# Four one-hot buffers and later joins in the first half of a graph layer

### What is the reference?

```python
NUM_USERS, NUM_ITEMS, NNZ, LATENT, MINI, N_LAYERS = 6250, 12500, 250000, 64, 16, 3

def _propagate(all_emb, rows, cols, vals):
    acc = all_emb
    x = all_emb
    for _ in range(N_LAYERS):
        x = segment_sum(vals[:, None] * x[cols], rows, num_segments=NUM_USERS + NUM_ITEMS)
        acc = acc + x
    return acc / (N_LAYERS + 1)

light = _propagate(concat([emb_user, emb_item]), graph_rows, graph_cols, graph_vals)
mm = _propagate(concat([mm_emb_user, mm_emb_item]), graph_rows, graph_cols, graph_vals)
users_emb = light[:6250][users] + upsample(mm[:6250][users])
items_emb = light[6250:] + upsample(mm[6250:])
return sigmoid(users_emb @ items_emb.T + bias_user[users] + bias_item.T)
```

### What does the change do?

The one-hot buffers become four: two in the ring as before, two in the head of `new`, which is idle then. Layers two and three use all eight PSUM banks as four slots of a pair and join pair d-4 before the one-hots of pair d; the first layer uses six banks as three slots, joins pair d-3, and keeps banks 6 and 7 for the look-ups. The look-ups of the first layer are done two chunks after each pair, from two buffers of run numbers, with their one-hots built four chunks at a time. The refill of the message ring moves to the step before the first join into it. The clearing of `new` waits until the last pair of the half is joined.

```diff
+AHEAD = [3, 4, 4]
+SLOT = [[0, 1, 2, 0, 1, 2, 0, 1]] + 2 * [[0, 1, 2, 3, 0, 1, 2, 3]]
+SINCE = [[next(b for b in range(1, 9) if of[(d - b) % 8] == of[d]) for d in range(8)] for of in SLOT]
...
-        hot = [ring[:, 2048 + s * 1024:3072 + s * 1024].bitcast(BF16).rearrange("p (k e) -> p k e", k=2) for s in range(2)]
+        hot = [of[:, a:a + 1024].bitcast(BF16).rearrange("p (k e) -> p k e", k=2)
+               for of, a in ((ring, 2048), (ring, 3072), (new, 0), (new, 1024))]
...
-        runs_r = ring[:, 8304:8816].bitcast(BF16)
+        runs_r = [ring[:, a:a + 512].bitcast(BF16) for a in (8304, 9856)]
...
+                pool.wait_ge(s_marked, layer + 1)
                 pool.memset(new[:, :], 0.0).then_inc(s_clean, 1)
...
-                            if not (first and d < 2):
-                                join(i * 8 + (layer * DUOS + d + 1), (d + 6) % 8)
+                            if not (first and d < AHEAD[layer]):
+                                join(i * 8 + (layer * DUOS + d + 5 - AHEAD[layer]), (d - AHEAD[layer]) % 8)
...
-                                last = nc.vector.tensor_scalar(hot[d % 2][:, k, :], idx[j // 2][:, j % 2 * 2 * CHUNK:(j % 2 + 1) * 2 * CHUNK],
+                                last = nc.vector.tensor_scalar(hot[d % 4][:, k, :], idx[j // 2][:, j % 2 * 2 * CHUNK:(j % 2 + 1) * 2 * CHUNK],
...
-                            if j == 1:
+                            if j == AHEAD[layer] - 1:
...
-                            if layer == 0 and j == 2 and not (final and h == 1):
-                                run_hots(i * 32 + 16 * (h + 2), i * 2 + (h + 1))
+                            if layer == 0 and j % 2 == 0 and not (final and h == 1):
+                                run_hots(i + h, 1 - h, j // 2)
...
-                            pe.wait_ge(s_added, i * 8 + (layer * DUOS + d + 1))
+                            pe.wait_ge(s_added, i * 8 + (layer * DUOS + d + 5 - SINCE[layer][d]))
+                        bank = SLOT[layer][d] * 2 + n % 2
...
-                        if layer == 0 and n % 8 == 7 and not (final and n == 15):
-                            look_up(i + n // 8, 1 - n // 8)
+                        if layer == 0 and n % 2 == 1 and not (final and n >= 8):
+                            if n % 4 == 1:
+                                at_r = look_half(i + n // 8, 1 - n // 8, n // 4 % 2)
+                            look_up(i + n // 8, 1 - n // 8, n // 2 % 4, at_r)
```

More of the change, by code:

```diff
@@ L323, in build @@
         s_idx = [sem(f"s_idx{b}") for b in range(2)]
-        s_drow = sem("s_drow")
+        s_drow = [sem(f"s_drow{h}") for h in range(2)]
         s_rhot = sem("s_rhot")
@@ L507, in _ @@
                         if layer == 0:
-                            sp.wait_ge(s_rhot, i * 2 + (h + 1))
+                            sp.wait_ge(s_rhot, i * 4 + (2 * h + 2))
                             sp.sem_inc(s_sppace, 1)
-                            sp.dma_start(runs_r, runs_d[0:1, bass.ds(i * (16 * P) + (CH0 + h * 8) * P, 8 * P)].broadcast_to([P, 8 * P])).then_inc(s_drow, 16)
+                            sp.dma_start(runs_r[h], runs_d[0:1, bass.ds(i * (16 * P) + (CH0 + h * 8) * P, 8 * P)].broadcast_to([P, 8 * P])).then_inc(s_drow[h], 16)
                         for b in range(2):
@@ L645, in _ @@
                         if n % 2 == 0:
-                            act.wait_ge(s_added, i * 8 + (layer * DUOS + n // 2 + 3))
+                            act.wait_ge(s_added, i * 8 + (layer * DUOS + n // 2 + 5))
                         for b in range(BLOCK):
@@ L1116, in _ @@
             dve.sem_inc(s_hots, 4)
-            dve.sem_inc(s_rhot, 1)
+            dve.sem_inc(s_rhot, 4)
             dve.sem_inc(s_found, 2)
-            dve.sem_inc(s_sent, 2)
+            dve.sem_inc(s_sent, 4)
             dve.sem_inc(s_msg, 16)
-            dve.sem_inc(s_added, 2)
+            dve.sem_inc(s_added, 4)
             dve.sem_inc(s_unit, 2)
@@ L1162, in join, with run_hots @@
                     dve.wait_ge(s_sent, sent)
-                    sums = psum[:, d % 2 * 2:d % 2 * 2 + 2, :].rearrange("p s (a e x f) -> p (s a) e f x", a=2, e=2, x=2)
+                    sums = psum[:, SLOT[layer][d] * 2:SLOT[layer][d] * 2 + 2, :].rearrange("p s (a e x f) -> p (s a) e f x", a=2, e=2, x=2)
                     nc.vector.tensor_reduce(msg_sums[:, d, :, :].rearrange("p a (e f) -> p a e f", f=F), sums, AX.X, ALU.add).then_inc(s_added, 1)
[L1166 to L1170, removed]
+                def run_hots(i, h, part, first=False):
+                    if part == 0:
+                        dve.wait_ge(s_drow[h], i * 16 + 16)
+                    if not first:
+                        dve.wait_ge(s_looked, i * 4 + (2 * h + part - 1))
+                    at = slice(part * 4 * P, (part + 1) * 4 * P)
                     for k in range(2):
-                        last = nc.vector.tensor_scalar(rhot[:, k, :], runs_r, lane_f[:, k:k + 1], None, ALU.is_equal)
+                        last = nc.vector.tensor_scalar(rhot[:, k, at], runs_r[h][:, at], lane_f[:, k:k + 1], None, ALU.is_equal)
                     last.then_inc(s_rhot, 1)
                 def place(i, h):
-                    dve.wait_ge(s_looked, i * 2 + (h + 1))
-                    nc.vector.tensor_reduce(found[:, h, :], psum[:, 4 + h, 0:8 * PARTS].rearrange("p (c x) -> p c x", x=PARTS),
+                    dve.wait_ge(s_looked, i * 4 + (2 * h + 2))
+                    nc.vector.tensor_reduce(found[:, h, :], psum[:, 6 + h, 0:8 * PARTS].rearrange("p (c x) -> p c x", x=PARTS),
                                             AX.X, ALU.add).then_inc(s_found, 1)
@@ L1202, in send @@
                             dve.wait_ge(s_sent, i * 8 + (layer * DUOS + d + 1))
-                            if not (first and d < 2):
-                                join(i * 8 + (layer * DUOS + d + 1), (d + 6) % 8)
+                            if not (first and d < AHEAD[layer]):
+                                join(i * 8 + (layer * DUOS + d + 5 - AHEAD[layer]), (d - AHEAD[layer]) % 8)
                             if j % 2 == 0:
                                 dve.wait_ge(s_idx[j // 2], i * 32 + (layer * BODIES * 2 + h + 1) * 16)
+                            if first and d == 2:
+                                dve.wait_ge(s_taken, layer * SPLITS + 2)
                             for k in range(2):
-                                last = nc.vector.tensor_scalar(hot[d % 2][:, k, :], idx[j // 2][:, j % 2 * 2 * CHUNK:(j % 2 + 1) * 2 * CHUNK],
+                                last = nc.vector.tensor_scalar(hot[d % 4][:, k, :], idx[j // 2][:, j % 2 * 2 * CHUNK:(j % 2 + 1) * 2 * CHUNK],
                                                                lane_f[:, k:k + 1], None, ALU.is_equal)
                             last.then_inc(s_hots, 1)
-                            if j == 1:
+                            if j == AHEAD[layer] - 1:
                                 if layer == 0:
@@ L1216, in send @@
                                 take(layer, d)
-                            if layer == 0 and j == 2 and not (final and h == 1):
-                                run_hots(i * 32 + 16 * (h + 2), i * 2 + (h + 1))
+                            if layer == 0 and j % 2 == 0 and not (final and h == 1):
+                                run_hots(i + h, 1 - h, j // 2)
                 if layer == 0:
-                    run_hots(16, None)
+                    for part in range(2):
+                        run_hots(0, 0, part, True)
                     send(0, True)
@@ L1229, in _ @@
                         send(i, False)
-                for d in range(2):
-                    join((layer + 1) * DUOS + d + 1, 6 + d)
+                for d in range(8 - AHEAD[layer], 8):
+                    join((layer + 1) * DUOS - 8 + d + 5, d)
                 def prepare(i, s):
@@ L1416, in supers, with look_up, look_half @@
                         max_val=(SUPERS - 1) * 2 * PARTS, skip_runtime_bounds_check_because="the chip clamps each above")[1]
[L1418 to L1424, removed]
-                        for k in range(2):
-                            last = pe.matmul(psum[:, 4 + h, m * PARTS:(m + 1) * PARTS], rhot[:, k, m * P:(m + 1) * P],
-                                             dflat[:, bass.ds(at_d[m % 4] + k * PARTS, PARTS)], start=(k == 0), stop=(k == 1))
-                    last.then_inc(s_looked, 1)
+                def look_up(i, h, part, at_d):
+                    for m in range(2):
+                        for k in range(2):
+                            c = part * 2 + m
+                            last = pe.matmul(psum[:, 6 + h, c * PARTS:(c + 1) * PARTS], rhot[:, k, c * P:(c + 1) * P],
+                                             dflat[:, bass.ds(at_d[part % 2 * 2 + m] + k * PARTS, PARTS)], start=(k == 0), stop=(k == 1))
+                    if part % 2 == 1:
+                        last.then_inc(s_looked, 1)
+                def look_half(i, h, half):
```

(20 more changed lines are left out.)

### What did one profiled run look like?

The page is one execution under the profiler, slowest core; times in us unless marked ns, Lnnn a source line. Parts: engine busy times, 40 slices in busy tenths (PEclk is TensorE's granted clock), DMA queues, the critical chain, the costliest instruction groups (busy, mean ns, idle before and its releaser), DMA issues.

```text
span 7040.5 us, 177039 instructions
## 1 busy us (share of the span) xinstructions
PE 4418.9 (63%) x58024; PEld 3979.1 (57%) x58262; DVE 5256.3 (75%) x7879; ACT 4121.2 (59%) x10170; POOL 2358.3 (33%) x2110
## 2 busy tenths in 40 slices
PE   5301111156676666998666666699956666659997
PEld 4200111056566556997555555599855555559992
DVE  9999999965555555999555555599965555559997
ACT  0155555244444445998545555599955555559986
POOL 0144332044444444000555555500045555550000
PEclk9755555567777777999777777799977777779998
DMA  9400000044444445664444444466534444446669
GB/s 342 187 0 0 0 0 0 6 124 144 140 142 141 141 142 138 160 160 125 135 136 135 140 135 146 141 159 159 138 130 142 138 139 142 145 140 156 159 168 311
DMA packets 740584, 931.06 MB, mean 132 GB/s; under 512 B 68989, under 2 KB 585886, under 8 KB 740144
## 3 DMA queue, kind: packets, MB, share of 16 engines
q1 hardware_dynamic: 647552, 675.42, 34.4%
q0 software_dynamic: 92672, 254.01, 10.0%
q10 hardware_dynamic: 304, 1.00, 0.1%
HBM read 539.05 MB, written 391.19 MB: 132 GB/s over the span
## 4 chain that ended last, share of the span: by engine, by line
DVE 30%; PE 27%; issue 23%; another core or an unknown queue 13%; DMA 2%; ACT 1%; DVEq 1%; POOL 0%; SPq 0%; POOLq 0%; ACTq 0%
PE psum L1479 9%; DVE ring L1208 9%; PE psum L1442 7%; PE psum L1473 5%; DVE ring L1164 4%; PE psum L1444 4%; DVE store L972 3%; DVE store L970 3%; DVE total L807 2%; DVE store L990 2%; DVE store L991 2%; DMA out<-new 1%; PE psum L1426 1%; PE psum L1347 1%
## 5 line engine op out<-in xcount | busy, mean ns | idle before, releaser
L649 ACT ACTIVATE ring<-ring 128x64 f32<-128x64 f32 x7680 | 1920.1, 335 | 1852.0 <-DVE ring L1164 1159.5
L725 POOL DMA_INDIRECT posts<-ring x1920 | 1940.3, 1011 | 3164.0 <-ACT ring L649 2693.1
L1442 PE MATMUL psum<-store,ring 128*128 x15360 | 2259.9, 264 | 1020.4 <-DVE ring L1208 585.7
L1442 PEld LDWEIGHTS psum<-store,ring 128*128 128x128 bf16 x15360 | 1866.5, 126 | 1191.4 <-issue 1164.2
L1164 DVE TENSOR_REDUCE ring<-psum 128x512 f32<-128x1024 f32 x960 | 1173.7, 1223 | 1584.1 <-remote 1524.2
L1444 PE MATMUL psum<-store,ring 128*128 x15360 | 2176.5, 231 | 166.0 <-issue 162.9
L1444 PEld LDWEIGHTS psum<-store,ring 128*128 128x128 bf16 x15360 | 1680.2, 116 | 240.9 <-issue 201.0
L1479 PE MATMUL psum<-ring 128*128 128x64 bf16 x15168 | 999.4, 225 | 2.9 <-issue 1.5
L1479 PEld LDWEIGHTS psum<-ring 128*128 128x128 bf16 x15168 | 959.8, 166 | 10.1 <-DVE ring L1246 1.7
L1208 DVE TENSOR_SCALAR ring<-ring,lane_f 128x1024 bf16<-128x1024 bf16 x1920 | 858.4, 489 | 9.9 <-DMA ring<-lanes_d 9.9
L708 POOL TENSOR_TENSOR ring<-store 128x1024 f32<-128x1024 f32 x157 | 370.3, 2359 | 811.4 <-DVE store L991 376.0
(11 more groups left out here) (231 smaller groups left out, 4090.5 us busy)
## 6 DMA issues: line engine op xcount, KB each, us to landing
ring<-lanes_d SPq DMA_DIRECT2D x480, 512.0 KB
ring<-posts SPq DMA_DIRECT2D x240, 516.0 KB
store<-posts SPq DMA_DIRECT2D x234, 516.0 KB
out<-new SPq DMA_DIRECT2D x96, 500.0 KB, 8.4
posts<-store SPq DMA_DIRECT2D x2, 20640.0 KB, 115.8
posts<-store SPq DMA_DIRECT2D x2, 20124.0 KB, 88.6
posts<-ring POOLq DMA_INDIRECT x1920
ring<-runs_d SPq DMA_DIRECT2D x80, 256.0 KB
```

The costliest lines, as they stand in the source:

```text
L649: last = nc.scalar.activation(of, of, ACT.Copy, scale=vring[:, h, c * BLOCK + b:c * BLOCK + b + 1])
L725: pool.indirect_dma_start(out=posts[:, :], out_offset=bass.IndirectOffsetOnAxis(ap=dring[:, h, c:c + 1], axis=0), in_=msg[:, n, :], in_off ...
L1442: pe.matmul(psum[:, c, b * 2 * F:(b + 1) * 2 * F], of, xflat[:, bass.ds(at_d[c] * F + k * XT, 2 * F)], start=(k == 0), stop=False, skip_gr ...
```

### What were the times without the change?

| what | value |
| --- | --- |
| median of the timed runs | 7005.43 us |
| the profiled execution's own time | 7042.26 us |
| its span | 7040.5 us |
| busy: VectorE / TensorE / ScalarE / GpSimd | 75% / 63% / 59% / 33% |
| mean granted TensorE clock | 0.768 |
| first half of the first layer, first to last gather matmul | 1440 to 2774 us |
| last gather matmul of the third layer | 6311.5 us |

### What did the forecast say?

TensorE was to bound layers two and three at 2.9 us a pair, or 2.6: 580 to 780 us saved, plus 170 to 260 in layer one, less clearing; 740 to 1,025, taken as 895, giving 6110 us, between 5910 and 6350.

### Did it help?

Run time went up by 1.7%.

The change made the kernel slower: 7121.46 us median of 8 runs (7114.56 to 7131.65) against 7005.39 us for the kernel before (8 runs), a ratio of 1.017 with a 95% interval of 1.0151 to 1.0189. The profiled spans are 7123.4 and 7040.5 us.

A forecast was written before the change was run, and what follows sets the result against it.

The forecast's parts named there:

- The limit is a round trip: First halves: no engine full; VectorE's joins and one-hots and TensorE's matmuls wait on each other, 3.82 us a pair in layer two.
- 0.52 us of issue gaps a pair: TensorE's gather in layer two: (52.3 + 26.4)/150 us a pair of issue gaps, taken to stay as they were.
- TensorE's work, put at 2.41 us a pair: Gather matmuls of layer two: 63.08 us busy over 26.2 pairs, at a clock of 0.76.
- TensorE sets 2.9 us a pair, GpSimd 2.5 us, and the larger of the two decides: Layers two and three, first halves: TensorE's work plus gaps outlasts GpSimd's two scatters, saving 580 us, up to 780.
- A better clock with fewer waits: TensorE's clock, 0.76 before, might rise once it waits less: 2.6 us a pair instead of 2.9.
- 170 to 260 us saved in the first layer: First layer, 94.7 pairs in 400 us: from 4.22 us a pair to 3.7, or 3.4 at a better clock.
- 0.9 us for look-ups: First layer: look-ups remain, 46.1 us of matmuls and 39.2 us of gaps over 94.7 pairs, per pair.
- About 5 us a layer for the later clearing of the accumulator: Clearing `new` later, after the joins, gives back perhaps 5 us a layer of the saving.
- DMA engines that hold the pace, as the way to a slower kernel: Lane-number broadcasts and scatters share DMA engines, holding 3.8 us a pair: 7050 us; slower by over 0.5% given 0.02.

### Why was the prediction wrong?

**The main cause.** While GpSimd issues a burst of indirect scatters, one close behind the other, TensorE soon all but stops, though the profile shows nothing that it waits for ("issue"). In the second layer of the changed kernel its sequencer records a median of 56 more instructions (weight loads and register operations, about 45 matmuls' worth) after the first scatter of a burst. Then TensorE crawls, at 2 to 3 matmuls a microsecond against 12 to 24 otherwise, until about a microsecond after the last scatter. The change took away TensorE's waits for one-hots and joins, 0.76 us for each pair of chunks (32 matmuls), but TensorE then stood in these stops instead: the unexplained "issue" gaps grew from 0.52 to 1.43 us a pair, and the sum went from 1.29 to 1.43 us (from 1.35 in the same stretch of the trace). Of the "issue" gaps 98% before and 95% after fall within a burst or 1 us behind it. So does about half of the waits for one-hots before; how much of the stops lay beside these waits is not shown further. With the same bytes written to consecutive rows by SyncE's queue in place of GpSimd's scatters, the changed kernel's gaps vanished (2.5 us in 211 pairs), layers two and three fell from 3.95 to 2.4 us a pair, and the kernel took 6188.65 us, 0.8865 of the kernel before. With scatters of 6% of the bytes, still issued by GpSimd, the gaps stayed at 1.38 us a pair, and scatters to consecutive rows, again issued by GpSimd, left 3.75 us a pair. It is GpSimd's issuing of the scatters, not their bytes or their rows.

**Why slower, and not only no faster.** What TensorE still does after the first scatter comes once for each burst, not for each scatter. Joins four pairs behind let three pairs finish together, so that GpSimd's bursts grew from 4.0 to 5.8 scatters in the second layer, and those 45 matmuls, 1.4 pairs of 32 matmuls, are spread over three pairs and not two. With the joins of layers two and three put back to two pairs behind, and everything else of the change kept, the kernel took 6938.17 us, 0.9942 of the kernel before, with bursts of 4.4 scatters. There TensorE waits for one-hots again, 0.63 us a pair, and "issue" falls to 0.59 us; how much of the gain comes from shorter bursts and how much from waits for one-hots beside the scatters is not parted. With GpSimd held back to bursts of about eight it took 7298.98 us, 1.0458, and "issue" rose to 1.64 us a pair in the second layer. So longer bursts do cost more, but most of that run's loss is in the first layer, whose bursts grew from 4.3 to 7.5 scatters (3.98 to 4.32 us a pair); layers two and three, from 5.8 to 8, lost 0.05 us a pair only.

Point by point:

- *"The limit is a round trip"* of joins, one-hots and matmuls: half right. With SyncE's queue writing in place of GpSimd's scatters, the kernel before does wait on it (170.0 us of 500 us for one-hots), and the change then takes 0.62 us a pair off layers two and three. With the scatters it is one of two limits, and taking it away leaves the other.
- *0.52 us of issue gaps a pair "that the change does not touch"*: the step that failed. They were carried over as a fixed cost although the profile gave no cause for them; they are stops that go with GpSimd's bursts, and they measured 1.43 us afterwards. TensorE's work, put at 2.41 us a pair, was 2.52 us, so that 2.9 became 3.96 us.
- *TensorE sets 2.9 us a pair, GpSimd 2.5 us, and the larger of the two decides*: wrong in form. GpSimd spends 1.26 us on each scatter, 2.5 us a pair, and for much of that TensorE hardly works, so the two add up in part: 2.52 us of work and 1.43 us of stops. Layers two and three measured 3.96 and 3.95 us, not 2.6 to 2.9 us.
- *A better clock with fewer waits*: it did not come. The granted clock was 0.73 in the second layer, as over that whole half before (0.76 in the shorter window that the forecast read). It averaged 0.80 in the crawls and 0.51, close to the lower of its two levels, in the runs between them.
- *170 to 260 us saved in the first layer*: the right sign, and 57 us. The forecast's own terms, 2.9 or 2.6 and 0.9 us for look-ups, add to 3.8 and 3.5 us a pair, not the 3.7 and 3.4 it went on with; 3.98 us were measured. Its bursts stayed short, 4.3 scatters, and the gaps before the look-up matmuls fell from 39.2 us in 94.7 pairs to 23.6 us in 101.8 pairs. But all its "issue" gaps together grew here too, from 0.86 to 1.11 us a pair.
- *About 5 us a layer for the later clearing of the accumulator*: hardly more than 1 us; 17 to 18 us pass from the marking matmul to the first sum in either trace.
- *DMA engines that hold the pace, as the way to a slower kernel*: the wrong suspect. They moved 222 GB/s in layer two, against 132 GB/s, once SyncE issued the writes. A slower kernel had been given a chance of 0.02.

What stays open is the path by which GpSimd's issuing reaches TensorE's sequencer. Its register loads are not slowed: between 3400 and 4100 us they have a median of 0.33 us and take 0.61 us at most. The trace records only 2 packets on the instruction queues between 3300 and 4560 us, both before 3352 us, so it shows no fetching that could be slowed. The Trainium skill, "Runtime: NRT & Kernel Launch", section "Instruction fetch mechanics", says that a sequencer fetches its instructions in blocks over its own DMA queue and that crossing from one block to the next is mostly hidden. The trace shows no such blocks during the stops, so no run here shows whether the 1.43 us of gaps a pair come from the supply of instructions. The Trainium skill, "DMA: Bandwidth & Descriptors", section "SWDGE vs HWDGE vs iDMA", says that cores of GpSimd write the descriptors of its DMAs to rings in SBUF, and that DMAs issued by SyncE do not touch this path. The runs with SyncE's writes agree as far as they go: the stops went with the issuer. Whether the descriptor writes themselves are what stops TensorE was not tried. Nor was GpSimd's issuing parted from the packets of its queue, of which the scatters of 64 bytes still had 13,135 in 800 us, against 19,246.

### What carries over to other kernels?

An "issue" wait of an engine is not a fixed cost: before it is carried into a forecast, lay the records of the other engines beside its gaps and see what each gap begins and ends with; here that could be read from the trace of the kernel before. Where a chain is loosened, ask what the engine that is set free meets next; buffers that let work bunch up also bunch up whatever is issued behind it. Indirect scatters by GpSimd beside dense matmuls are to be counted as time on TensorE too, here 1.43 us for two, and in these runs a short burst was cheaper than a long one for each scatter in it.

### What did the hardware show that was not expected?

- Past the first 56 records or so of a burst, indirect scatters of GpSimd, 1.26 us each, cost TensorE most of its pace, nearly alike whether each row has 1,032 bytes or 64 (1.43 and 1.38 us of gaps a pair), and little less when the rows are consecutive and not scattered (3.75 and 3.95 us a pair).
- ScalarE showed no such stop: its activations of 128x64 kept their 335 ns, 24 of them in a row in 6.10 us, and 15.0 us of its waits in 800 us are put to "issue". But in the crawl shown above it had little to do, 0.74 us of 4.29, so this is no test.
- Broadcasts and writes from SyncE's queue at 222 GB/s, a DMA share of 0.93, left TensorE without such stops (2.5 us in 500) at a granted clock of 0.93.
